# Second-layer expert weights read in place by register address, the linear half read by ScalarE, rotary pairs from two products

**Trace summary.** The page is one execution under the profiler, slowest core; times in us unless marked ns, Lnnn a source line. Parts: engine busy times, 40 slices in busy tenths (PEclk is TensorE's granted clock), DMA queues, the critical chain, the costliest instruction groups (busy, mean ns, idle before and its releaser), DMA issues.

```text
span 586.0 us, 11831 instructions
## 1 busy us (share of the span) xinstructions
PE 473.3 (81%) x3638; PEld 299.4 (51%) x3690; DVE 480.3 (82%) x1775; ACT 352.8 (60%) x679; POOL 391.3 (67%) x511
## 2 busy tenths in 40 slices
PE   0490776967699989988999999988999987887874
PEld 0270212433376657666676667666776654333532
DVE  6948897888587979799897989799897986897563
ACT  0236011554586877586876877587786865455862
POOL 9341777777276857597566866597576867777750
PEclk9985755999799999999999999999999999888998
DMA  9956827226411434116321434116321435454562
GB/s 271 348 198 151 260 86 159 97 76 154 86 49 43 115 80 102 56 34 151 86 59 38 117 86 106 49 46 145 81 60 41 120 83 136 136 139 134 149 173 73
DMA packets 71817, 67.02 MB, mean 114 GB/s; under 512 B 9499, under 2 KB 63387, under 8 KB 69659
## 3 DMA queue, kind: packets, MB, share of 16 engines
q1 hardware_dynamic: 67659, 57.87, 36.8%
q0 software_dynamic: 4096, 8.40, 5.0%
HBM read 37.78 MB, written 28.45 MB: 113 GB/s over the span
## 4 chain that ended last, share of the span: by engine, by line
PE 33%; DVE 28%; POOL 17%; issue 9%; DMA 8%; ACT 2%; SPq 2%; ACTq 0%; DVEq 0%; POOLq 0%
POOL sorted_d L551 11%; DVE bank L796 9%; PE bank L1021 8%; PE bank L983 4%; DVE lin L862 4%; PE bank L1050 4%; PE bank L1093 3%; DMA xs<-sorted_d 3%; PE bank L954 3%; PE bank L1081 3%; DVE glu L858 2%; DVE rowmax L796 2%; PE bank L1029 2%; PE bank L1071 2%; PE bank L995 1%
## 5 line engine op out<-in xcount | busy, mean ns | idle before, releaser
L796 DVE CUSTOM_DVE_ANT_0 bank<-bank,mask 128x512 f32<-128x512 f32 (+3 forms) x512 | 240.3, 515 | 40.5 <-PE bank L983 39.3
L601 ACT ACTIVATE probs<-bank 128x512 f32<-128x512 f32 x320 | 188.4, 602 | 95.4 <-PE bank L964 63.1
L983 PE MATMUL bank<-ks,qs 96*128 96x512 bf16 (+3 forms) x512 | 132.7, 322 | 44.1 <-DVE rowmax L796 29.1
L539 POOL TENSOR_SCALAR lin<-lin,xall 128x128 f32<-128x128 f32 x144 | 90.7, 640 | 83.3 <-DVE lin L862 83.3
L954 PE MATMUL bank<-qs,ks 128*128 128x384 bf16 (+3 forms) x460 | 104.0, 296 | 3.5 <-ACT probs L601 1.9
L983 PEld LDWEIGHTS bank<-ks,qs 96*128 96x128 bf16 x512 | 45.5, 101 | 96.2 <-DVE rowmax L796 60.4
L1021 PE MATMUL bank<-probs,vs 128*16 128x512 f32 (+3 forms) x1024 | 87.4, 463 | 2.0 <-ACT probs L601 0.7
L551 POOL DMA_INDIRECT sorted_d<-xall,index x64 | 63.2, 987 | 32.7 <-issue 19.1
L796 DVE DVE_READ_ACCUMULATOR2_ANT rowmax<- 128x1 f32 x512 | 73.0, 143 | 0.0
L662 ACT COPY xall<-weights 128x840 f32 x72 | 64.2, 892 | 5.1 <-DMA sorted_d<-xall,index 3.6
L954 PEld LDWEIGHTS bank<-qs,ks 128*128 128x128 bf16 x512 | 47.6, 99 | 35.0 <-issue 4.8
(11 more groups left out here) (157 smaller groups left out, 713.5 us busy)
## 6 DMA issues: line engine op xcount, KB each, us to landing
parts_d<-parts SPq DMA_DIRECT2D x8, 768.0 KB, 3.8
ks<-parts_d SPq DMA_DIRECT2D x96, 64.0 KB
sorted_d<-probs SPq DMA_DIRECT2D x4, 1152.0 KB, 8.6
xs<-sorted_d SPq DMA_DIRECT2D x72, 64.0 KB, 2.2
y_d<-slot SPq DMA_DIRECT2D x72, 64.0 KB, 1.5
xall<-in_x SPq DMA_DIRECT2D x16, 256.0 KB, 4.5
xp<-xnT_d SPq DMA_DIRECT2D x14, 256.0 KB, 4.8
qs<-parts_d SPq DMA_DIRECT2D x16, 192.0 KB
```

The source lines that it names most:

```text
L539: nc.gpsimd.tensor_scalar(lin[:, a % HBUF, at], lin[:, a % HBUF, at], chosen[:, a % WBUF, LIN_B + c:LIN_B + c + 1], None, ALU.add).then_in ...
L601: nc.scalar.activation(dst, src, ACT.Exp, scale=float(DH) ** -0.5).then_inc(exp_done, 1)
L796: ins = v.tensor_tensor_reduce(out=scores, in0=scores, in1=mask[:, S - w:S], scale=1.0, scalar=LEAST, op0=ALU.add, op1=ALU.max, accum_out= ...
L983: ins = nc.tensor.matmul(out[:, col:col + w], qs[par][0:MROW, h, P * qt:P * (qt + 1)], ks[par][0:MROW, h, 0:w], start=True, stop=True, ski ...
```

**Timings so far.**

| what | value |
|---|---|
| median of 3 runs | 588.61 us (584.16 to 590.67) |
| profiled execution | 587.79 us, span 586.0 us |
| mean granted TensorE clock | 0.93 |
| TensorE (PE) busy | 473.3 us, 81% |
| VectorE (DVE) busy | 480.3 us, 82% |
| GpSimd (POOL) busy | 391.3 us, 67% |
| ScalarE (ACT) busy | 352.8 us, 60% |

**Task.**

```python
xn = _layernorm(x)                                   # x: (8, 512, 128)
K, Q, V = split(einsum('bsd,ed->bse', xn, W_KQV))    # 16 heads of 8
yr, yi = xr * cos - xi * sin, xr * sin + xi * cos    # rotary, on even/odd pairs of Q and K
s = softmax(causal(Q K^T / sqrt(8))) V @ W_O.T
# mixture: t = rms-normalised xn, top 2 of 8 experts for each row
h = t @ w1 + b1                                      # 128 -> 512
x_glu = minimum(h[..., ::2], 7.0)
x_lin = clip(h[..., 1::2], -7.0, 7.0)
a = x_glu * sigmoid(1.702 * x_glu) * (x_lin + 1.0)   # 256
y = a @ w2 + b2                                      # 256 -> 128
out = x + s * silu(xn + sum(we * y))
```

**Patch.** Three things change. The copy of the weights ends ahead of the second layer (516 instead of 840 columns); TensorE reads the expert's number into a register itself, and the second layer's weights and bias straight from `weights` at an address made of that register. The linear half of the first layer is read out of PSUM by two ScalarE activations that add the bias plus 1, after VectorE has read the other half; GpSimd clips it in one operation and multiplies, in place of two additions and the multiplication. The rows of the query and key projections are ordered so that one product holds the even members of all pairs of both, and a second one the odd members; VectorE still does four operations on them, two for each product, and the pieces go to memory in two transfers in place of one.

```diff
-W1_AT, W2_AT, B2_AT, B1_AT = 0, 2 * I, 2 * I + 2 * D, 2 * I + 2 * D + D // 2
-W_COLS = B1_AT + 8
+W1_AT, B1_AT, W2_AT, B2_AT = 0, 2 * I, 2 * I + 4, 2 * I + 4 + 2 * D
+W_COLS, CHOSEN = B2_AT + D // 2, W2_AT
...
-        for c in range(4):
-            put(i, q0 + c, "Q", (b, c))
+        for c in range(2):
+            put(i, q0 + 2 * c, "Q", (b, c))
...
-        reader = {"Q": (roped, 1), "V": (v_copied, 1), "F": (slot_copied, 1), "H": (halves_read, 2),
+        reader = {"Q": (roped, 1), "V": (v_copied, 1), "F": (slot_copied, 1), "H": (lin_read, 1),
...
-                        sp.dma_start(parts_d[a % 2].rearrange("a c d (h q) -> (d h) (a c) q", h=H),
-                                     parts[:, :, :, :].rearrange("p a c q -> p (a c) q")).then_inc(parts_out, 16)
+                        for n in range(2):
+                            sp.dma_start(parts_d[a % 2, n].rearrange("c e i (h q) -> (i h) (c e) q", h=H),
+                                         parts[n * HALF_P:(n + 1) * HALF_P, :, :, :].rearrange("p c e q -> p (c e) q")
+                                         ).then_inc(parts_out, 16)
...
-                        pool.wait_ge(halves_read, 2 * (a + 1))
-                        for c in range(2):
-                            at = slice(P * c, P * (c + 1))
-                            nc.gpsimd.tensor_scalar(lin[:, a % HBUF, at], lin[:, a % HBUF, at],
-                                                    chosen[:, a % WBUF, LIN_B + c:LIN_B + c + 1], None,
-                                                    ALU.add).then_inc(lin_biased, 1)
-                        pool.wait_ge(lin_biased, 2 * (a + 1))
+                        pool.wait_ge(lin_read, a + 1)
+                        nc.gpsimd.tensor_scalar(lin[:, a % HBUF, :], lin[:, a % HBUF, :], 1.0 - LIMIT, 1.0 + LIMIT,
+                                                ALU.max, ALU.min).then_inc(lin_clipped, 1)
+                        pool.wait_ge(lin_clipped, a + 1)
+                        pool.wait_ge(glu_read, a + 1)
...
-                            act.wait_ge(ready["F"], a)
+                            act.wait_ge(ready["H"], a - WBUF + 1)
                         e = act.value_load(expert[0:1, a:a + 1], min_val=0, max_val=E - 1)
-                        src = weights[:, :, :].rearrange("p e n -> p (e n)")[:, bass.ds(e * W_COLS, W_COLS)]
+                        src = flat_weights[:, bass.ds(e * W_COLS, CHOSEN)]
                         nc.scalar.copy(chosen[:, a % WBUF, :], src).then_inc(weights_chosen, 1)
...
+                    elif name == "H2":
+                        act.wait_ge(ready["H"], a + 1)
+                        act.wait_ge(glu_read, a + 1)
+                        act.wait_ge(weights_chosen, a + 1)
+                        src, w = ring_bank(("H", a)), chosen[:, a % WBUF, :]
+                        for c in range(2):
+                            ins = nc.scalar.activation(lin[:, a % HBUF, P * c:P * (c + 1)], src[:, I + P * c:I + P * (c + 1)],
+                                                       ACT.Identity, bias=w[:, LIN_B + c:LIN_B + c + 1])
+                        ins.then_inc(lin_read, 1)
...
-                        dst, tab = ((qk, cos), (qk_sin, sin))[c % 2]
-                        v.tensor_tensor(dst[:, c // 2, :], ring_bank((name, a)), tab[:, :], ALU.mult).then_inc(roped, 1)
+                        src = ring_bank((name, a))
+                        v.tensor_tensor(qk[:, c, :], src, cos[:, :], ALU.mult)
+                        v.scalar_tensor_tensor(qk_sin[:, 1 - c, :], src, (1.0, -1.0)[c], sin[:, :], ALU.mult, ALU.mult
+                                               ).then_inc(roped, 1)
...
-                        ins.then_inc(halves_read, 1)
-                        for c in range(2):
-                            ins = v.tensor_scalar(lin[:, a % HBUF, P * c:P * (c + 1)], src[:, I + P * c:I + P * (c + 1)],
-                                                  w[:, LIN_LO + c:LIN_LO + c + 1], w[:, LIN_HI + c:LIN_HI + c + 1],
-                                                  ALU.max, ALU.min)
-                        ins.then_inc(halves_read, 1)
+                        ins.then_inc(glu_read, 1)
...
-                            w = chosen[:, (a - LAG) % WBUF, :]
+                            e = pe.value_load(expert[0:1, a - LAG:a - LAG + 1], min_val=0, max_val=E - 1)
                             for c in range(2):
                                 nc.tensor.matmul(dst[:, Y_AT], hid[:, a % HBUF, P * c:P * (c + 1)],
-                                                 w[:, W2_AT + D * c:W2_AT + D * (c + 1)], start=(c == 0), stop=False)
-                            ins = nc.tensor.matmul(dst[:, Y_AT], ones3[:, :], w[:, B2_AT:B1_AT].bitcast(BF16), start=False, stop=True)
+                                                 flat_weights[:, bass.ds(e * W_COLS + W2_AT + D * c, D)], start=(c == 0), stop=False)
+                            ins = nc.tensor.matmul(dst[:, Y_AT], ones3[:, :], flat_weights[:, bass.ds(e * W_COLS + B2_AT, D // 2)].bitcast(BF16), start=False, stop=True)
...
-    wq = np.concatenate([wqm[order], wqm[swapped], wk[order], wk[swapped]], axis=0).T
+    wq = np.concatenate([wqm[even], wk[even], wqm[odd], wk[odd]], axis=0).T
```

More of the change, by code:

```diff
@@ L25 @@
 HALF = H // 2
+HALF_P = P // 2
 VC = 16
@@ L48 @@
 STEPS = UNITS * H // 2
-W1_AT, W2_AT, B2_AT, B1_AT = 0, 2 * I, 2 * I + 2 * D, 2 * I + 2 * D + D // 2
-W_COLS = B1_AT + 8
-GLU_B, LIN_LO, LIN_HI, LIN_B = (B1_AT + 2 * n for n in range(4))
+W1_AT, B1_AT, W2_AT, B2_AT = 0, 2 * I, 2 * I + 4, 2 * I + 4 + 2 * D
+W_COLS, CHOSEN = B2_AT + D // 2, W2_AT
+GLU_B, LIN_B = (B1_AT + 2 * n for n in range(2))
 NF = (B * S * 2) // P + E
@@ L219, in build @@
         weights = sb("weights", [P, E, W_COLS])
-        chosen = xall[:, :, :].rearrange("p t d -> p (t d)")[:, 0:WBUF * W_COLS].rearrange("p (n c) -> p n c", n=WBUF)
+        chosen = xall[:, :, :].rearrange("p t d -> p (t d)")[:, 0:WBUF * CHOSEN].rearrange("p (n c) -> p n c", n=WBUF)
+        flat_weights = weights[:, :, :].rearrange("p e n -> p (e n)")
         w1, b1 = weights[:, :, W1_AT:W1_AT + 2 * I], weights[:, :, B1_AT:B1_AT + 4]
-        b2 = weights[:, :, B2_AT:B1_AT].bitcast(BF16)
-        wq, wv, wo = sb("wq", [P, 4 * P]), sb("wv", [P, D]), sb("wo", [P, D])
+        b2 = weights[:, :, B2_AT:W_COLS].bitcast(BF16)
+        wq, wv, wo = sb("wq", [P, 2 * P]), sb("wv", [P, D]), sb("wo", [P, D])
         cos, sin = sb("cos", [P, S]), sb("sin", [P, S])
@@ L233, in build @@
         qk_sin = sb("qk_sin", [P, 2, S])
-        parts = sb("parts", [P, 2, 3, S], BF16)
+        parts = sb("parts", [P, 3, 2, S], BF16)
         xp = sb("xp", [P, S])
@@ L296, in build @@
         y_d = dram("y_d", (NF * P, D))
-        parts_d = dram("parts_d", (2, 2, 3, DH, H * S), BF16)
+        parts_d = dram("parts_d", (2, 2, 3, 2, DH // 2, H * S), BF16)
         m_d = dram("m_d", (2, 3, HALF * S), BF16)
@@ L325, in build @@
         y_out = [sem(f"y_out{n}") for n in range(FBUF)]
-        slot_copied, halves_read, tanh_done, prod_done, hid_done, lin_biased = (sem(n) for n in (
-            "slot_copied", "halves_read", "tanh_done", "prod_done", "hid_done", "lin_biased"))
+        slot_copied, glu_read, tanh_done, prod_done, hid_done, lin_clipped, lin_read = (sem(n) for n in (
+            "slot_copied", "glu_read", "tanh_done", "prod_done", "hid_done", "lin_clipped", "lin_read"))
         c_in, s_in, mix_step, mix_tanh, out_done = (sem(n) for n in ("c_in", "s_in", "mix_step", "mix_tanh", "out_done"))
         gathered = [sem(f"gathered{n}") for n in range(YBUF)]
-        reader = {"Q": (roped, 1), "V": (v_copied, 1), "F": (slot_copied, 1), "H": (halves_read, 2),
+        reader = {"Q": (roped, 1), "V": (v_copied, 1), "F": (slot_copied, 1), "H": (lin_read, 1),
                   "OT": (acts_done, 1), "mT": (mT_copied, 1), "AT": (aT_copied, 1), "WO": (s_copied, 1)}
@@ L348, in cut @@
             if name == "sum":
-                by.wait_ge(roped, NTH["Q", (b, 3)])
+                by.wait_ge(roped, NTH["Q", (b, 1)])
                 engine.tensor_tensor(qk[:, :, :], qk[:, :, :], qk_sin[:, :, :], ALU.add).then_inc(qk_sum, 1)
@@ L352, in cut @@
                 by.wait_ge(hi_done, NTH["hi", b])
-                engine.tensor_tensor(qk[:, :, :], qk[:, :, :], parts[:, :, 0, :], ALU.subtract).then_inc(rest_done, 1)
+                engine.tensor_tensor(qk[:, :, :], qk[:, :, :], parts[:, 0, :, :], ALU.subtract).then_inc(rest_done, 1)
             elif name == "low":
                 by.wait_ge(mid_done, NTH["mid", b])
-                engine.tensor_tensor(parts[:, :, 2, :], qk[:, :, :], parts[:, :, 1, :], ALU.subtract).then_inc(low_done, 1)
+                engine.tensor_tensor(parts[:, 2, :, :], qk[:, :, :], parts[:, 1, :, :], ALU.subtract).then_inc(low_done, 1)
         block = ctx.enter_context(nc.Block())
@@ L392, in _ @@
                             sp.wait_ge(xnT_out, 16 * B)
-                        sp.wait_ge(ready["Q"], NTH["Q", (min(a + 1, B - 1), 3)])
```

(34 more changed lines are left out.)

**Estimate beforehand.** TensorE and VectorE were taken to hold each other up through the score banks and the ring, so savings count in part; -12 - 12 + 16 - 2 = -10 us gave 578 us, range 561 to 597 us.

**Outcome.** The edit cost 1.7% of the run time.

| | before | after |
|---|---|---|
| median of 4 runs | 586.38 us (581.55 to 590.67) | 597.21 us (593.36 to 598.66) |
| ratio to before | | 1.017, 95% interval 1.012 to 1.022 |
| profiled span | 586.0 us | 596.0 us |
| TensorE / VectorE busy | 473.3 / 480.3 us | 469.2 / 451.4 us |
| ScalarE / GpSimd busy | 352.8 / 391.3 us | 371.6 / 379.1 us |

A forecast was written before the change was run, and what follows sets the result against it.

The forecast's parts named there:

- VectorE's lighter work: Mixture slots: VectorE's reading of the linear half, 52.0 us busy, leaves; 12 of some 23 us on the chain counted gained.
- two products fewer: Query and key projections: two of four products go, half of their 4% of the chain, about 12 us of TensorE gained.
- TensorE's register load: Every slot: TensorE's sequencer reads the expert's number; queued products hide about half of 31 us, so 16 us are lost.
- fewer waits: TensorE: some 2 us gained from waits that the lighter VectorE no longer causes.
- the 23 us: Span that the chain, by its 4% share, runs through VectorE's reading of the linear half; 12 us counted as gained.
- the bank held over two engines: First layer's PSUM ring bank, held over two engines; with ScalarE's waiting in order, leaves 12 of 23 us gained.
- the 31 us: TensorE's register load over all slots, 72 times 0.43 us, if nothing hides it.

**Why the prediction was wrong: a split transfer that was left out, and a relief on the wrong engine.**

The forecast was 578 us as the sum of four terms: 12 us gained from VectorE's lighter work, 12 us from two products fewer, 16 us lost to TensorE's register load, and 2 us gained from fewer waits. The kernel took 597.2 us beside 586.4 us: 10.8 us lost in place of 10 us gained. As an estimate from the runs that follow, the split that was left out is some 12 us of these 21 us and VectorE's relief 12 to 20 us; the register load, forecast 7 to 13 us too dear, takes part of it off again.

**The main cause: the pieces of queries and keys go to memory in two transfers of 64 partitions.** This step was missing from the sum, at nothing and without a reason, though the diff showed it. The kernel before with this alone took 600.6 us beside 587.2 us (2.2% more), and the changed kernel with one transfer again, for which query and key rows were interleaved, took 584.5 us beside 587.6 us (a ratio of 0.996 in place of 1.017). That is some 12 us for the split, as much as the whole loss. What it does stands in the trace of SyncE's queue, which issues the transfers in order. One issue of all 128 partitions takes SyncE 0.37 us, two halves take 0.62 us each (medians), and the two issues behind them get slower too (1.25 and 1.66 us where they had been 0.54 and 0.82 to 1.01 us). Behind these come the stack loads, which bring the pieces back for the score products, and then the mixture's input rows. In one sequence's turn, near 330 us, the first stack load came 5.34 us after the pieces in place of 3.93 us, and the input rows 10.6 us after in place of 8.0 us. Before the change TensorE had waited for input rows for 1.3 us between 250 and 500 us; afterwards it was 3.5 us, 1.8 us of it at 344 us, and the granted clock then was 0.57 for 4 us. From the pieces of that sequence to those of the next it took 69.9 us, where it had been 65.2 us before, and 64.6 us in the kernel with one transfer. The Trainium skill says of such a pair, on its page "DMA: Bandwidth & Descriptors", section "Rules for kernel authors": two transfers to disjoint halves of the partitions are not worth making, since both spread over the same engines, and one of 128 partitions is to be used. The trace agrees: from issue to landing each half took 4.2 us, and the single transfer 3.8 us before and 3.6 us in the changed kernel with one transfer (medians).

The waits for input rows and the lower clock are only a part of these 12 us. With VectorE's reading put back, and the split still in, the changed kernel took 598.0 us, and in its trace TensorE didn't wait for input rows between 250 and 500 us and had the full clock from 190 to 490 us.

**VectorE's 52 us, forecast to bring 12 us, brought nothing in the whole change, and alone a loss.** The chain before ran through this reading for 4% of the span, and half of that was taken as gain. But a share of the chain says where the last chain ran, not that a shorter piece shortens it: with ScalarE reading the linear half as the only part of the change, the kernel took 594.8 us beside 586.6 us (1.3% more), and VectorE waited 61 us for score products in place of 27 us. So most of the freed time became waiting for TensorE, and TensorE came to wait for ScalarE, for 15 us in four places, more than the 12.3 us that its waits for VectorE fell by. Half of the 23 us had been taken off for ScalarE's waiting in order and the bank held over two engines, which was too little: ScalarE works in order, and each slot now makes it stand until VectorE has read the first half (18.1 us of its idle time in the changed kernel). In the whole change putting the reading back changed nothing (598.0 us), so that its cost is not one number; the copy is shorter there and TensorE late for other reasons, but no run separates these.

**The two products came out at the size forecast.** With one transfer and everything else as changed, two products took a ratio of 0.996 and four took 1.016: 2.0%, 12 us, as forecast. The figure came from half of a share of the chain, as VectorE's did, which failed, so the agreement is in part luck; and two products alone on the kernel before were not run.

**The register load was right in kind and too dear in size.** Forecast were 16 us, half of 72 times 0.43 us. It takes TensorE's sequencer 0.30 and 0.15 us, nearly as on ScalarE, but the idle time of the second layer's matmuls rose only from 0.7 to 11.6 us, about a third of the 31 us, so that more than half stayed hidden. Alone on the kernel before, the load cost 4.6 us (1.0078). Putting the copy of the second layer's weights back in its place gave 9 us with the split transfer and 3 us without. The 2 us for fewer waits were tested by no run; in the changed kernel TensorE's waits for VectorE between 150 and 500 us did fall, from 13.2 to 0.9 us, and 6.4 us of waits for ScalarE took their place.

The parts don't add strictly, as the 9 and 3 us of the load and the 7.8 and 0 us of the reading show. With the products' 12 us, which were measured inside the changed kernel, and the other three parts alone it is -12 + 12.7 + 7.8 + 4.6 = 13 us beside the 10.8 us measured, no more apart than the noise allows.

What stays open: why half of the partitions take SyncE longer to issue than all of them, and by which waits the later loads come to 12 us, beyond those for input rows and the lower clock.

**What to carry to other kernels.**

Read the diff for what it does to the queues as well as to the engines: one more transfer in a queue that serves loads in order delays everything behind it. Here loads that came 1 to 3 us later in each sequence went with a loss of some 12 us, though TensorE had hardly waited for input rows before. Ask of every microsecond freed whether the engine that is freed was being waited for, and of every microsecond moved what the new engine stands waiting for in order. When rows must be regrouped, look for an order of the partitions that keeps one transfer and the same shape of the loads: here it turned a change that lost 1.7% into one that, with the copy kept, gained 0.9%.

**What the runs showed of the hardware.**

A stack load whose memory side has three dimensions took SyncE 598 ns to issue, one with two dimensions 295 ns, for the same bytes. There are 18 such loads in each sequence; with the pieces in one transfer the kernel with the three-dimension loads took 656.2 us, the one with two dimensions 584.5 us.

VectorE's last step of a slot, reading two operands out of SBUF, took 1.85 us where it normally takes 0.42 us, and it ended only after GpSimd's addition of two operands beside it had ended (start, length, in the kernel after):

```profile
250.25 2.34 POOL L352 TENSOR_TENSOR qk<-qk,qk_sin 128x1024 f32<-128x1024 f32 x1
251.02 1.85 DVE L877 SCALAR_TENSOR_TENSOR lin<-tanh_g,lin 128x256 f32<-128x256 f32 x1
```

All five steps that began during this addition took 1.85 to 1.87 us. In the kernel before, at 249.4 us, the step began 0.17 us ahead of the addition and took 0.41 us. Its mean over 150 to 500 us rose from 458 to 651 ns. The Trainium skill has this on its page "Advanced Engine Details and Errata", section "GPSIMD Details": GpSimd shares a read and a write interface with VectorE, and VectorE's instructions with two SBUF inputs conflict with it. The trace agrees with the pair above; VectorE had time to spare, and no run took this apart.
